# Cross-attention and mixture-of-experts layer: the first batch's head rebuilt, query rows placed through DRAM

## The chip, the cores and the metric

The kernel runs on one core of one Trainium2 chip. The metric is the device time of one execution in microseconds. The execution that the hardware profiler recorded is one of its own; its time and its span stand beside the timed runs below.

## The reference, cut to what matters

One layer, with B = 4 batches of S = 256 rows, width D = 128, KV = 1601 keys, 16 heads of 8, E = 8 experts of width F = 512 of which each row takes 2:

```python
def attention(q, kv, mask):                       # q = layernorm(x), kv = ctx_1024
    qh, kh, vh = split_heads(q @ Wq + bq), split_heads(kv @ Wk + bk), split_heads(kv @ Wv + bv)
    scores = einsum('bhqd,bhkd->bhqk', qh, kh) / sqrt(128) + mask * -1e9     # mask: 4 x 1 x 256 x 1601
    out = einsum('bhqk,bhkd->bhqd', softmax(scores), vh)
    return merge_heads(out) @ Wo + bo

x = x + attention(layernorm(x), ctx_1024, mask)
n = layernorm(x)
comb = top-2 softmax of cosine(n @ Wp.T, sim_matrix) / temperature
x = x + sum_e comb[e] * (gelu(n @ W1[e] + b1[e]) @ W2[e] + b2[e])
```

## The kernel before, in words

Scores are computed transposed, keys on the partitions, in bf16 with three parts each for query and key. The six products of parts that count are laid as rows of one contraction: `kstack` holds the key parts (and rows of ones), `qstack` the query parts (and a shift for each query, so that the exponent stays in range); two heads of a pair stand on the lower and the upper 64 partitions. These rows are put in place by DMA: `stack_keys` (L379, issued by SP; one DMA for each head and part, 12 for each head group `hg`), `place_shift` (L398, SP) and the loop at L510 to L520 (issued by POOL: 96 DMAs for all four batches at once, from the parts `qpart`, which lie in SBUF).

The work is written out by hand for each engine and ordered by semaphores. It has a head (the list `before`, L82): bias columns, ctx transposed (`ctxT`), keys (`kT`), x normalised and transposed (`xnT0`), queries (`q`) for all batches, the shift, all values (`v`) of batch 0, and three mask steps. Each entry is a step that PE carries out into a PSUM bank and DVE or ACT reads (`misc_step`; `by_act` says which of the two). In the head DVE also splits queries (L962 to L968) and, with ACT, keys (`key_extremes`, `split_keys_first`) into their parts.

Then come four batches of 52 slots: four head groups times 13 blocks of 128 keys (the last has 65). In a slot PE computes one score tile of 128 keys x 4 heads x 256 queries (L665), DVE adds the mask (`add_mask`, L1109) into one of nine buffers, ACT takes the exponential two slots later (L831), and PE multiplies with the values some slots later (L716). Two PSUM buffers hold scores, so PE runs at most two slots ahead of DVE. The lists `first_batch` and `during` say in which slot a further step is done (mask transposes, the next batch's ctx, k and v, the last batch's output and gate); the feed-forward units of the batch before are spread over the slots too (L737, L747). PE, ACT and DVE each go through the same slots in order.

SP issues its DMAs in this order: ctx of batch 0, weights and biases, masks 0 to 2 (MB = 3 buffers of two key blocks each, `load_mask`), key rows of head group 0, shift rows, masks 3 to 6, ctx of batch 1, key rows of the other groups; then `w1`, `w2` (once the queries, which lie in its last columns as `qs`, are read), and for each next batch its first MB masks, key rows of group 0, a further ctx, shift rows, the other masks and key rows.

POOL makes the constants, writes the ones rows of `kstack` by memset (L460), raises variances to -1/2 (`rstd`), sends the query rows, adds `bo` to x, raises the norms of `sim` (L529), and for each next batch splits the keys (`split_keys`) and the shift. DVE's `norm_sim` and `scale_sim` stand in slots 12 and 25 of batch 0; the second waits for L529.

Of the kernel before, what the change touches and what calls it, by code (L numbers as in the profile page):

```python
# [24 lines left out]
P = 128  # L25
# [28 lines left out]
def layer(nc, x, ctx_kv, mask, Wq, bq, Wk, bk, Wv, bv, Wo, bo, Wp, sim, temp, W1, b1, W2, b2, out):  # L54
# [10 lines left out]
    QDMAS = 4 * len(TERMS)  # L65
# [5 lines left out]
    NT = B * TT  # L71
    FC = F // P
# [6 lines left out]
    MB = 3  # L79


    before = [("bias", 0, 0)] + [("ctxT", 0, i) for i in range(NK4)] + [("kT", 0, i) for i in range(NK4)] + \  # L82
        [("xnT0", 0, i) for i in range(NT // 4)] + [("q", 0, i) for i in range(B * S // BANK)] + \
        [("shift", 0, 0)] + [("v", 0, i) for i in range(NK4)] + [("maskT", 0, i) for i in range(MB)]
# [4 lines left out]
                   (26, "simT", 0, 0), (28, "WpT", 0, 0), (30, "WpSim", 0, 0)]  # L89
# [10 lines left out]
    def by_act(step):  # L100
        return step[0] in SCALAR_KINDS
# [52 lines left out]
    taken_at = {g + 1: n // NCH for g, tiles in values_in.items() for n in tiles if n % NCH == NCH - 1}  # L154

    with ExitStack() as ctx:
# [99 lines left out]
        def attempt(ctx, exact):  # L256
# [101 lines left out]
            def _(sp):  # L358
                def load_ctx(b):
                    full = (NCH - 1) * P  # L360
                    if b > 0:
# [956 lines left out]
```

## Time and profile before

| | us |
|---|---|
| median of 3 runs | 475.14 |
| lowest, highest | 475.03, 476.55 |
| the profiled execution | 479.72 |
| its span, first to last instruction | 478.1 |
| first DVE add of a mask (slot 0 of batch 0) | 51.79 |
| DVE add of slot 48 of batch 0 | 122.62 |

The profile is of one execution, with a mean granted TensorE clock of 0.926 of 2.4 GHz. Engines are PE (TensorE), PEld (its weight loads), DVE (VectorE), ACT (ScalarE), POOL (GpSimd) and SP. A row of the timeline has start, length, engine, line, operation, output <- input, count, and in brackets how long the engine sat idle before it and what ended that. The length of a row with a count runs from the first start to the last end.

### The profile page before, as it was taken

How to read it: one execution, taken by the hardware profiler on the slowest of the kernel's cores; microseconds unless marked ns; L12 is line 12 of the kernel's file. 1: busy time of each engine (PE TensorE's matmuls, PEld its weight loads, DVE VectorE, ACT ScalarE, POOL GpSimd, SP SyncE). 2: the span in 40 equal slices, each digit the busy share in tenths (PEclk: the TensorE clock that was granted, in tenths of full speed). 3: DMA queues.
4: the chain of work that ended last, by engine and by line, in shares of the span. 5: the costliest groups of instructions: out<-in, count | busy, mean ns of one | idle time of the engine just before them, and what ended most of it. 6: DMA issues, size and time to landing. Idle time of an engine off the chain costs nothing.

```text
span 478.1 us, 9551 instructions
## 1 busy us (share of the span) xinstructions
PE 395.9 (83%) x3686; PEld 224.3 (47%) x3686; DVE 368.0 (77%) x590; ACT 309.8 (65%) x382; POOL 122.8 (26%) x221
## 2 busy tenths in 40 slices
PE   0816698677887979999998979999979799988793
PEld 0505333223343535554663535655635465356683
DVE  3394589899599697988977889889887888955432
ACT  1402587688587587578975796588956866773250
POOL 9279998480000016400000129000000000001000
PEclk9967579899799897999998989999989799999998
DMA  7023754924434000233332000224400000000000
GB/s 219 0 44 59 204 100 88 369 59 110 118 67 106 1 1 2 49 99 84 67 66 69 1 1 8 49 72 75 75 20 2 1 1 1 2 0 13 0 1 18
DMA packets 27697, 27.78 MB, mean 58 GB/s; under 512 B 6022, under 2 KB 21756, under 8 KB 27644
## 3 DMA queue, kind: packets, MB, share of 16 engines
q1 hardware_dynamic: 22492, 24.58, 21.1%
q0 software_dynamic: 3072, 1.59, 1.8%
q10 hardware_dynamic: 2080, 0.93, 0.7%
q8 instruction: 30, 0.49, 0.4%
q14 instruction: 23, 0.19, 0.1%
HBM read 15.04 MB, written 0.52 MB: 33 GB/s over the span
## 4 chain that ended last, share of the span: by engine, by line
PE 64%; DVE 19%; issue 7%; SPq 3%; ACT 3%; POOL 2%; DMA 1%; DVEq 0%; POOLq 0%; ACTq 0%
PE pv L716 16%; PE ffn L747 13%; PE score L665 10%; PE ffn L737 10%; DVE tiles L1109 9%; PE misc L600 3%; PE misc L584 2%; POOL kstack L461 2%; PE misc L591 2%; SPq L403 2%; DVE kmax L927 1%; DVE hid L1178 1%; DMA mask_nat<-in_mask_Bx1xSxS_ff_dram 1%; SPq L394 1%; PE misc L580 1%
## 5 line engine op out<-in xcount | busy, mean ns | idle before, releaser
L1109 DVE TENSOR_TENSOR tiles<-score,maskT 128x1024 f32<-128x1024 f32 (+1 forms) x208 | 248.5, 1217 | 32.0 <-PE score L665 20.4
L831 ACT ACTIVATE tiles<-tiles 128x1024 f32<-128x1024 f32 (+1 forms) x208 | 210.4, 1052 | 27.0 <-DVE tiles L1109 25.1
L716 PE MATMUL pv<-tiles,vals 128*9 128x256 f32 (+1 forms) x1664 | 117.0, 402 | 0.1
L665 PE MATMUL score<-qstack,kstack 51*128 51x256 bf16 (+1 forms) x832 | 85.8, 290 | 10.3 <-DVE tiles L1109 9.9
L747 PE MATMUL ffn<-w,hid 128*128 128x128 f32 x512 | 68.5, 287 | 2.1 <-DVE xs L1195 1.3
L737 PE MATMUL ffn<-xn2T,w 128*128 128x256 f32 x256 | 66.8, 397 | 1.6 <-DVE hid L1178 1.5
L747 PEld LDWEIGHTS ffn<-w,hid 128*128 128x128 f32 x512 | 63.0, 198 | 8.9 <-issue 5.7
L665 PEld LDWEIGHTS score<-qstack,kstack 51*128 51x128 bf16 (+1 forms) x832 | 25.5, 97 | 77.4 <-issue 39.7
L716 PEld LDWEIGHTS pv<-tiles,vals 128*9 128x9 f32 (+1 forms) x1664 | 36.2, 92 | 48.9 <-issue 24.7
L535 POOL TENSOR_TENSOR rstd<-var_eps,minus_half 128x2 f32<-128x2 f32 x4 | 2.8, 707 | 214.1 <-DVE var_eps L1029 214.1
L518 POOL DMA_DIRECT2D qstack<-hid x96 | 52.4, 555 | 12.0 <-DVE hid L962 12.0
L737 PEld LDWEIGHTS ffn<-xn2T,w 128*128 128x128 f32 x256 | 45.2, 192 | 15.0 <-issue 6.5
L840 ACT ACTIVATE hid<-ffn,bias_cols 128x256 f32<-128x256 f32 x48 | 20.2, 471 | 37.1 <-PE ffn L737 35.9
L1195 DVE SCALAR_TENSOR_TENSOR xs<-ffn,comb,xs 128x128 f32<-128x128 f32 x64 | 22.3, 348 | 24.2 <-PE ffn L747 23.3
L851 ACT ACTIVATE hid<-hid 128x1024 f32<-128x1024 f32 x32 | 31.8, 1048 | 3.4 <-DVE hid L1178 2.8
L1178 DVE TENSOR_TENSOR hid<-ffn,bias_cols 128x512 f32<-128x512 f32 x40 | 26.9, 686 | 7.8 <-PE ffn L737 7.3
L600 PE MATMUL misc<-ident,mask_nat 128*128 128x128 f32 (+1 forms) x92 | 17.7, 318 | 12.8 <-DMA mask_nat<-in_mask_Bx1xSxS_ff_dram 10.3
L817 ACT ACTIVATE maskT<-misc 128x512 f32<-128x512 f32 (+1 forms) x25 | 14.0, 559 | 20.7 <-PE misc L600 20.7
L485 POOL TENSOR_TENSOR kT<-kT,kpart 128x128 f32<-128x128 f32 (+1 forms) x39 | 14.9, 421 | 23.0 <-DVE ub L936 23.0
L600 PEld LDWEIGHTS misc<-ident,mask_nat 128*128 128x128 f32 (+1 forms) x92 | 11.6, 158 | 18.7 <-issue 12.8
L809 ACT ACTIVATE kT<-misc,bias_cols 128x512 f32<-128x512 f32 (+1 forms) x13 | 7.8, 601 | 16.5 <-PE misc L584 16.5
L492 POOL TENSOR_TENSOR kpart<-kT,kpart 128x128 bf16<-128x128 f32 (+1 forms) x39 | 14.9, 421 | 0.2
(162 smaller groups left out, 280.3 us busy)
## 6 DMA issues: line engine op xcount, KB each, us to landing
mask_nat<-in_mask_Bx1xSxS_ff_dram SPq DMA_DIRECT2D x24, 256.0 KB, 3.2
kstack<-kpart SPq DMA_DIRECT2D x64, 75.0 KB
kstack<-kpart SPq DMA_DIRECT2D x64, 50.0 KB
ctx_nat<-in_ctx_dram SPq DMA_DIRECT2D x4, 768.0 KB
w<-in_L_ffn_W_dram SPq DMA_DIRECT2D x1, 2048.0 KB, 9.3
kstack<-kpart SPq DMA_DIRECT2D x64, 25.0 KB
qstack<-hid POOLq DMA_DIRECT2D x96, 16.0 KB, 2.3
xs<-in_x_dram ACTq DMA_DIRECT2D x1, 512.0 KB, 7.3
```

What stands on the lines that cost most here:

```text
L518: pool.dma_start(qstack[row:row + times * (HD - 1) + 1:times, :, pair], qpart[qp][head * HD:(head + 1) * HD, :].rearrange("d (b s) -> d b ...
L600: last = nc.tensor.transpose(misc[0:k, at:at + P], mask_nat[:, n4 % MB, t, j * P:j * P + k], ident[:, :])
L665: last = nc.tensor.matmul(to[0:k, a * BANK + j * S:a * BANK + (j + 1) * S], kstack[rt, pair, ch * P:ch * P + k], qstack[rt, b, pair], star ...
L716: last = nc.tensor.matmul(pv[32 * j:32 * j + HD + 1, 0:S], vals[0:k, ch, 4 * hg + j, :], tiles[0:k, g % NB, at:at + S], start=(ch == 0), s ...
L737: last = nc.tensor.matmul(bank[:, j * S:(j + 1) * S], w1[:, h * HALF + e, c * P:(c + 1) * P], xn2T[:, :], start=True, stop=True)
L747: last = nc.tensor.matmul(bank[:, 0:D], hid[:, e * FC + c, part * P:(part + 1) * P], w2[:, (h * HALF + e) * FC + c, :], start=(c == 0), st ...
L831: nc.scalar.activation(tiles[0:k, g % NB, :], tiles[0:k, g % NB, :], ACT.Exp).then_inc(exp_done, 1)
L840: last = nc.scalar.activation(hid[:, c, :], ffn[(b * UNITS + place[unit]) % 2][:, j * S:(j + 1) * S], ACT.Identity, bias=bias_cols[:, k:k ...
L851: nc.scalar.activation(layer_e, layer_e, ACT.Gelu).then_inc(gelu_done, 1)
L1109: return nc.vector.tensor_tensor(tiles[0:k, buffer, :].rearrange("p (h s) -> p h s", h=4), scores[0:k, :].rearrange("p (h s) -> p h s", h= ...
L1178: nc.vector.tensor_tensor(hid[:, e * FC + 2 * part:e * FC + 2 * part + 2, :], ffn[(b * UNITS + place[unit]) % 2][:, :].rearrange("p (c s) ...
L1195: nc.vector.scalar_tensor_tensor(out=xs[:, n2, :], in0=ffn[n % 2][:, 0:D], scalar=comb[:, t, g_e:g_e + 1], in1=xs[:, n2, :], op0=ALU.mult, ...
```

## The change

Batch 0 is prepared alone, in blocks of 512 keys, and the rest of the queries is moved into the slots of batch 0.

- x of batch 0 is loaded first, the rest behind it; ctx comes in four DMAs with a semaphore each; the biases stand first on SP's queue; six weights (`bo`, `b2`, `sim`, `Wp`, `Wo`, temperature) are loaded by POOL instead of ACT.
- The ones rows come from a small memset (3 x 1601 bf16) and two DMAs of POOL.
- `first_keys` splits each block of k as soon as it is there: ACT writes the first part straight from PSUM (`k0_done`), DVE subtracts it, ACT writes the second part (`second_part`), DVE the third, one block later. The next batches' `split_keys` on POOL stays.
- Query parts of 256 columns (batch 0) are split in the head, of 768 columns (batches 1 to 3) one instruction group at a time in slots 15 to 18. `send_queries` writes each part to DRAM with one DMA and reads the rows back with two DMAs for each of the six products, in two calls.
- A shift part goes to both row halves in one DMA. MB is 5 instead of 3. v 1 to 3 are in slots 3, 6 and 8 as for the other batches; `norm_sim`, `scale_sim`, `simT`, `WpT` and `WpSim` some slots later.

```diff
-    MB = 3
-    before = [("bias", 0, 0)] + [("ctxT", 0, i) for i in range(NK4)] + [("kT", 0, i) for i in range(NK4)] + \
-        [("xnT0", 0, i) for i in range(NT // 4)] + [("q", 0, i) for i in range(B * S // BANK)] + \
-        [("shift", 0, 0)] + [("v", 0, i) for i in range(NK4)] + [("maskT", 0, i) for i in range(MB)]
+    QTILES = [(0, TT), (TT, 3 * TT), (3 * TT, NT)]
+    MB = 5
+    before = [("ctxT", 0, 0), ("ctxT", 0, 1), ("bias", 0, 0), ("kT", 0, 0), ("ctxT", 0, 2), ("xnT0", 0, 0), ("kT", 0, 1),
+              ("ctxT", 0, 3), ("q", 0, 0), ("kT", 0, 2), ("kT", 0, 3), ("maskT", 0, 0), ("shift", 0, 0),
+              ("maskT", 0, 1), ("v", 0, 0), ("maskT", 0, 2)]
     first_batch = [(0, "maskT", 0, 3), (1, "maskT", 0, 4), (2, "maskT", 0, 5), (4, "maskT", 0, 6),
-                   (26, "simT", 0, 0), (28, "WpT", 0, 0), (30, "WpSim", 0, 0)]
+                   (5, "xnT0", 0, 1), (9, "xnT0", 0, 2), (11, "q", 0, 1), (13, "q", 0, 2),
+                   (29, "simT", 0, 0), (31, "WpT", 0, 0), (33, "WpSim", 0, 0)]
...
-                            sp.wait_ge(*((kcopy_done, kp + 1) if kp < PARTS - 1 else (ksplit_done, 1)))
+                            sp.wait_ge(*((k0_done, NK4), (k1_done, NK4), (ksplit_done, 1))[kp])
...
-                        for a in range(2):
-                            row = RT * a + i
-                            sp.dma_start(qstack[row:row + 1, b], shift_part[i][a:H:2, :]).then_inc(shift_in, 16)
+                        sp.dma_start(qstack[i:i + RT + 1:RT, b], shift_part[i][:, :]).then_inc(shift_in, 16)
...
-                for a in range(2):
-                    nc.gpsimd.memset(kstack_flat[RT * a:RT * a + PARTS, :].bitcast(U32),
-                                     0x3F803F80).then_inc(consts, 1)
-                pool.wait_ge(consts, 3)
+                link(nc.gpsimd.memset(ones, 1.0))
+                for a in range(2):
+                    pool.dma_start(kstack[RT * a:RT * a + PARTS, :, :], each_row(ones, PAIRS)).then_inc(ones_in, 16)
...
+                for dst, src in ((bo_all[:, :], rows(bo, P)), (b2_rows[:, :], b2), (sim_rows[:, :], sim), (wp[:, :], Wp),
+                                 (wo[:, :], Wo), (tiny[:, 0:1], bass.AP(temp.tensor, temp.offset, [[0, P], [1, 1]]))):
+                    pool.dma_start(dst, src).then_inc(wrest_in, 16)
+                def send_queries(b0, b1, first):
+                    for qp in range(PARTS):
+                        pool.wait_ge(qsplit_done, first + qp + 1)
+                        pool.dma_start(q_dram[qp, b0:b1].rearrange("b p s -> p b s"),
+                                       qpart[qp][:, b0 * S:b1 * S].rearrange("p (b s) -> p b s", s=S)
+                                       ).then_inc(q_out[first + qp], 16)
+                    for qp, kp in sorted((qp, kp) for kp, qp in TERMS):
+                        pool.wait_ge(q_out[first + qp], 16)
+                        times = PARTS - kp
+                        for a in range(2):
+                            row = RT * a + ROW0[kp] + qp
+                            heads = q_dram[qp, b0, a * HD:(a + 1) * HD, :]
+                            heads = bass.AP(heads.tensor, heads.offset,
+                                            [list(heads.ap[0]), [2 * HD * S, PAIRS * (b1 - b0)], list(heads.ap[1])])
+                            pool.dma_start(qstack[row:row + times * (HD - 1) + 1:times, b0:b1].rearrange("d b p s -> d (b p) s"), heads
+                                           ).then_inc(qs_in[min(b0, 1)], 16)
...
-                for hg in range(HG):
-                    for qp, kp in sorted((qp, kp) for kp, qp in TERMS):
-                        pool.wait_ge(qsplit_done, qp + 1)
-                        times = PARTS - kp
-                        for head in range(HG * hg, HG * hg + HG):
...
+                send_queries(0, 1, 0)
+                pool.wait_ge(ve_ready, 2)
+                nc.gpsimd.tensor_tensor(rstd[:, TT:NT], var_eps[:, TT:NT], minus_half[:, TT:NT],
+                                        ALU.pow).then_inc(rstd_ready, 1)
...
+                send_queries(1, B, PARTS)
                 pool.wait_ge(sq_pool, 1)
                 nc.gpsimd.tensor_tensor(tiny[0:E, 3:4], tiny[0:E, 2:3], minus_half[0:E, 0:1],
                                         ALU.pow).then_inc(rsim_ready, 1)
...
+                def first_keys(i, bank):
+                    k0, k1 = i * BANK, min((i + 1) * BANK, KV)
+                    dve.wait_ge(k0_done, i + 1)
+                    nc.vector.scalar_tensor_tensor(out=kT[:, k0:k1], in0=bank[:, 0:k1 - k0],
+                                                   scalar=bias_cols[:, EF + 1:EF + 2], in1=kpart[0][:, k0:k1],
+                                                   op0=ALU.add, op1=ALU.subtract).then_inc(krest_done, 1)
...
+                    link(nc.vector.tensor_reduce(kmax4[:, i:i + 1], kpart[0][:, k0:k1], AX_X, ALU.max,
+                                                 apply_absolute_value=True))
...
+                    for j in [i - 1] * (i > 0) + [i] * (i == NK4 - 1):
+                        dve.wait_ge(k1_done, j + 1)
+                        k0, k1 = j * BANK, min((j + 1) * BANK, KV)
+                        link(nc.vector.tensor_tensor(kpart[2][:, k0:k1], kT[:, k0:k1], kpart[1][:, k0:k1], ALU.subtract))
...
                     if kind == "v" and i == 0:
-                        dve.wait_ge(w_in, 16 * 8)
...
+                        dve.wait_ge(x_in, 16)
+                        norm_first(TT, NT, 2)
+                        scale_first(TT, NT, 2)
+                        dve.wait_ge(w_in, 16 * 2)
...
-                        if b == 0 and slot == 12:
+                        if b == 0 and slot == 24:
                             norm_sim()
-                        if b == 0 and slot == 25:
+                        if b == 0 and REST_SLOT <= slot <= REST_SLOT + PARTS:
...
+                            split_queries(1, B, PARTS, slot - REST_SLOT)
+                        if b == 0 and slot == 27:
                             scale_sim()
```

## Rows read from the trace of the kernel before

**Rows 1.** Page, part 1: busy us (share of the span) xinstructions.

```profile
PE 395.9 (83%) x3686; PEld 224.3 (47%) x3686; DVE 368.0 (77%) x590; ACT 309.8 (65%) x382; POOL 122.8 (26%) x221
```

**Rows 2.** Stretches: from:to, length, busy us of PE, PEld, DVE, ACT, POOL; clock, DMA.

```profile
0.00:51.80 51.80, 20.60 (x82) 14.13 (x82) 25.63 (x56) 10.72 (x15) 38.59 (x60) 0.84 0.37 92
51.80:67.30 15.50, 13.86 (x101) 5.27 (x102) 13.16 (x12) 11.25 (x14) 15.50 (x30) 0.55 0.60 145
67.30:119.00 51.70, 40.46 (x473) 15.08 (x470) 48.88 (x64) 41.34 (x47) 30.22 (x57) 0.97 0.55 153
```

**Rows 3.** Timeline of the head, POOL, PE and DVE: the memset and what ends with it.

```profile
1.80 10.91 POOL L461 MEMSET kstack<- 3x6404 uint32 x2
12.86 0.29 PE L565 MATMUL misc<-ident,bias_rows 34*128 34x34 f32 x1 [12.86 <-POOL kstack L461]
10.36 2.38 DVE L1220 TENSOR_SCALAR var_eps<-moments 128x8 f32<-128x8 f32 x1
```

**Rows 4.** Arrival of x in the timeline, and one stretch (last column GB/s).

```profile
8.14 1.65 DVE L1213 BATCH_NORM_STATS2 stats<-xs 128x6 f32<-128x128 f32 x8 [6.17 <-DMA xs<-in_x_dram]
4.00:5.00 1.00, 0.00 (x0) 0.00 (x0) 0.00 (x0) 0.00 (x0) 1.00 (x1) 1.00 1.15 347
```

**Rows 5.** Timeline of the head: durations of its operations on PE, ACT, DVE, POOL.

```profile
16.79 3.75 PE L584 MATMUL score<-ctxT,wk 128*128 128x512 f32 x4 [0.79 <-ACT ctxT L800]
38.87 3.39 PE L591 MATMUL ffn<-wv,ctxT 128*128 128x128 f32 x16
20.58 0.69 ACT L809 ACTIVATE kT<-score,bias_cols 128x512 f32<-128x512 f32 x1 [1.02 <-PE score L584]
15.26 2.14 DVE L1226 TENSOR_SCALAR hid<-xs,moments,rstd 128x128 f32<-128x128 f32 x8 [1.63 <-POOL rstd L473]
26.15 0.69 DVE L962 CAST hid<-w 128x1024 bf16<-128x1024 f32 x1
26.88 1.23 DVE L964 TENSOR_TENSOR hid<-w,hid 128x1024 f32<-128x1024 f32 x1
31.14 2.38 DVE L927 TENSOR_REDUCE kmax<-kT 128x1 f32<-128x512 f32 x4
41.46 0.67 DVE L976 TENSOR_TENSOR vals<-ffn,bv_all 128x512 f32<-128x512 f32 x1
13.47 1.68 POOL L473 TENSOR_TENSOR rstd<-var_eps,minus_half 128x8 f32<-128x8 f32 x1
```

**Rows 6.** SP's issues: key rows of 16 and 8 rows (chain of waits), then shift rows.

```profile
37.98 0.68 SPq L394
42.19 0.62 SPq L394
42.85 4.05 SPq L403 DMA_DIRECT2D qstack<-shift_part  x6
```

**Rows 7.** Timeline at slot 0 of batch 0.

```profile
50.06 1.09 PE L600 MATMUL misc<-ident,mask_nat 128*128 128x128 f32 x4 [6.28 <-DMA mask_nat<-in_mask_Bx1xSxS_ff_dram]
51.79 1.23 DVE L1109 TENSOR_TENSOR tiles<-score,maskT 128x1024 f32<-128x1024 f32 x1 [8.61 <-ACT maskT L817]
```

**Rows 8.** POOL's query DMAs (ns min/median/max); output DMAs, last column us to landing.

```profile
L518 POOL DMA_DIRECT2D qstack<-hid x96: 544/547/1046, 27.2 to 79.0; - x96
out_dram<-xs SPq DMA_DIRECT2D x4, 128.0 KB, 2.2
```

**Rows 9.** Timeline of batch 0: slot 17, split of batch 1's keys, its stacking, slot 48.

```profile
75.45 2.35 DVE L1109 TENSOR_TENSOR tiles<-score,maskT 128x1024 f32<-128x1024 f32 x2 [0.59 <-PE score L665]
92.14 4.96 POOL L485 TENSOR_TENSOR kT<-kT,kpart 128x128 f32<-128x128 f32 x13 [5.99 <-DVE ub L936]
103.81 8.82 SPq L394 DMA_DIRECT2D kstack<-kpart  x12
120.95 1.09 PE L600 MATMUL misc<-ident,mask_nat 128*128 128x128 f32 x4 [4.01 <-DMA mask_nat<-in_mask_Bx1xSxS_ff_dram]
122.62 1.22 DVE L1109 TENSOR_TENSOR tiles<-score,maskT 128x1024 f32<-128x1024 f32 x1 [3.51 <-PE score L665]
```

More of the change, by code:

```diff
@@ L71, in layer @@
     NT = B * TT
+    QTILES = [(0, TT), (TT, 3 * TT), (3 * TT, NT)]
+    REST_SLOT = 15
     FC = F // P
@@ L100, in by_act @@
     def by_act(step):
+        if step[1] == 0 and step[0] in ("kT", "xnT0", "q"):
+            return step[0] != "kT" and step[2] > 0
         return step[0] in SCALAR_KINDS
@@ new lines, in split_queries @@
+                def split_queries(b0, b1, first, part):
+                    cols = slice(b0 * S, b1 * S)
+                    if part == 0:
+                        nc.vector.tensor_copy(qpart[0][:, cols], qs[:, cols]).then_inc(qsplit_done, 1)
+                    elif part == 1:
+                        dve.wait_ge(qsplit_done, first + 1)
+                        link(nc.vector.tensor_tensor(qrest[:, cols], qs[:, cols], qpart[0][:, cols], ALU.subtract))
+                        nc.vector.tensor_copy(qpart[1][:, cols], qrest[:, cols]).then_inc(qsplit_done, 1)
+                    elif part == 2:
+                        dve.wait_ge(qsplit_done, first + 2)
+                        nc.vector.tensor_tensor(qpart[2][:, cols], qrest[:, cols], qpart[1][:, cols],
+                                                ALU.subtract).then_inc(qsplit_done, 1)
+                    else:
+                        nc.vector.scalar_tensor_tensor(out=qabs[:, cols], in0=qs[:, cols], scalar=-1.0, in1=qs[:, cols],
+                                                       op0=ALU.mult, op1=ALU.max).then_inc(qabs_done, 1)
@@ L970, in misc_step @@
+                        dve.wait_ge(dve_took, by_vector[number["bias", 0, 0]])
+                        nc.vector.tensor_scalar(qs[:, 0:S], misc[:, 0:S], INV_SQRT_D, bias_cols[:, EF:EF + 1],
+                                                ALU.mult, ALU.add).then_inc(dve_took, 1)
+                        dve.wait_ge(dve_took, by_vector[n])
+                        for part in range(PARTS + 1):
+                            split_queries(0, 1, 0, part)
                     elif kind == "v":
@@ new lines, in scale_first @@
+                def scale_first(n0, n1, nth):
+                    dve.wait_ge(rstd_ready, nth)
+                    for n in range(n0, n1):
+                        nc.vector.tensor_scalar(xn1[:, n * D:(n + 1) * D], xs[:, n, :], moments[:, n, 0:1],
+                                                rstd[:, n:n + 1], ALU.subtract, ALU.mult).then_inc(xn1_ready, 1)
+                dve.wait_ge(x0_in, 16)
+                norm_first(0, TT, 1)
+                dve.wait_ge(consts, 1)
+                link(nc.vector.tensor_scalar(negblk[:, :].rearrange("p (a j) -> p a j", a=2),
+                                             blk[:, :].rearrange("p (j a) -> p a j", a=2), -1.0, None, ALU.mult))
@@ L1228, in _ @@
                 for n, (kind, b, i) in enumerate(before):
-                    if kind == "shift":
-                        for part in range(NK4):
-                            key_extremes(0, part)
-                        split_keys_first()
+                    if kind == "kT" and i == 0:
+                        scale_first(0, TT, 1)
                     if kind == "v" and i == 0:
-                        dve.wait_ge(w_in, 16 * 8)
-                    if n > 0:
-                        misc_step(n, kind, b, i)
```

204 lines of the change are left out of this document (109 added, 95 removed).

## The prediction

> **What bounds the kernel now.** I read the page first. PE is busy 83% and DVE 77% of the span [rows 1], but a share says nothing of a stage, so next the table of stretches [rows 2]. From 0 to 51.80 us no score has been added to a mask: PE works 20.60 of 51.80 us, DVE 25.63. This head is a chain of hand-overs, bound by none. From 51.80 to 119 DVE works 13.16 + 48.88 of 67.2 us: the first batch is DVE's (a slot is one add of some 1.22 us), except up to 67.3, where the granted clock is 0.55, mostly the lower level (1.2 GHz), and PE works 13.86 of 15.50. The later batches are not touched and keep their lengths.
>
> Then the timeline of the head. PE starts at 12.86, released by POOL's memset of the ones rows, which takes 10.91; a DVE instruction on 8 columns takes 2.38 and ends with the memset [rows 3]. Loads are no cause: x is there at 8.14 and DMA moves some 350 GB/s at 5 us [rows 4]. At the end SP issues twelve key rows at 0.62 to 0.68 us, six shift rows in 4.05, and only then masks 3 to 6 [rows 6]; PE waits 6.28 for mask 3, and DVE's first add, the end of the head, starts at 51.79 [rows 7].
>
> Last the end of batch 0. PE waits 4.01 for mask 3 of batch 1, behind that batch's shift rows on SP, and DVE loses 3.51 [rows 9].
>
> **The change, part by part.** All times before are of the profiled execution (479.72 us, span 478.1); the sum is carried to the median, 475.14, as a difference, since all its terms are differences.
>
> *Start.* The memset leaves PE's way: ident is ready by 2 us. What PE now waits for is data. Ahead of wk stand x and three weights (704 KB) on ACT's queue and biases, ctx and wk (0.9 MB) on SP's: 1.6 MB at about 0.3 MB/us from 3 us on [rows 4], so wk lands near 8.5 (7.5 to 10). The six other weights go to POOL at about 7 us, before it has queries to send; nothing reads them before slot 12.
>
> *Keys and queries by blocks.* At the lower clock a block of k takes PE 1.9 (3.75 for two), ACT 0.69 to read it, DVE 0.67 to subtract and 0.7 for the maximum [rows 5]. kT 0 runs 8.5 to 10.4 and ACT has its first part at 11.1. From there DVE has in order: three blocks and a rest, 4.5; third parts, 2.2; xnT and q of 256 columns, 0.8; the split, a quarter of the 1024-column rows (0.69 cast, 1.23 subtract), 1.6; maximum and bound, 0.6; gaps, 0.8. That is 10.5 us, with 1.2 of waiting for kT 1. So the query parts are out at 17.0, 17.7 and 18.1, the keys split at 22.8 and the shift rows by 25. ACT and PE run beside it.
>
> *SP.* It can send first key parts at 18.0: 12 x 0.72 with gaps gives 26.6, three shift DMAs (each now both row halves) 2.0 more: 28.6, landed by 30.8 (2.2, as the writes of the output land [rows 8]). Masks 3 and 4 are already in. This alone would give a first add at 31.5.
>
> *POOL.* Here lies the unknown. Before, a query DMA moves 32 runs of 512 B and costs 0.547 us of POOL [rows 8], 96 of them. After, for batch 0, three writes of 128 runs and twelve reads of 64; for the rest, writes of 384 and reads of 192. No row shows POOL with so many. Low end: 0.547 whatever the runs. High end: in proportion, 17 ns a run (2.2, 1.09, 6.6 and 3.3 us). SP's key DMAs cost 0.62 with 8 rows and 0.68 with 16 [rows 6], some 4 to 8 ns a row on a large fixed part; I add 4 ns for each run past 32: 0.95, 0.68, 2.0 and 1.22 us. Then: writes from 17.0 to 19.9; the first has landed by 20.2 (0.95 and 2.2); twelve reads to 28.4.
>
> Behind this POOL has the rstd of the other six tiles (6/8 of 1.68: 1.3 us [rows 5]), for which DVE waits with all that is queued on it, v 0 and slot 0 first. 29.7; six scalings at 0.27 [rows 5], 31.4; v 0, 32.1; PE then does mask step 3 and the score, 1.7. **First add at 33.8 instead of 51.79: 18.0 us saved** (20.0 with the low end, 9.7 with the high: 17.0 + 6.6 + 13.1 + 5.4 = 42.1; loads 1.5 later take 1.5 off).
>
> Of the prices that only a page gives: the Trainium skill (DMA: Bandwidth & Descriptors, Anatomy of one DMA — SWDGE path) calls descriptor generation small, with many emitted before a further cost shows. By it the low end holds and the sum gains 2 us; no run here shows it. Against the change speaks the Trainium skill's SBUF — State Buffer (SBUF: two separate sides, the "DVE blocks DMA" trap): GpSimd can't write descriptors while DVE copies in a two-port mode. The 96 query DMAs stand at a median of 547 ns and a longest of 1046 beside DVE's casts and adds [rows 8], so here that is worth under 1 us, which is inside the range.
>
> *Batch 0, added work.* Splitting 768 columns is moved into slots 15 to 18, where DVE is the bound: 2 x 0.52 + 3 x 0.92 = 3.8 us in full. v 1 to 3 move to slots 3, 6 and 8: 1.6 us of DVE; with xnT and q for the rest, in slots 5 to 13, PE gets 8 x 0.21 (3.39 for 16 [rows 5]) twice and 1.05, 0.5, 1.9, 0.9. Where the clock is low up to slot 11, PE is the fuller engine [rows 2] and pays up to 5.3; if the clock rises sooner, DVE's 2.3 idle us there cover the 1.6. I take 2.7. **Sum 6.5 lost** (3.8 to 9.1).
>
> *Queries of the rest.* POOL sends them between slot 15 and its next deadline. The nearest are DVE's scale_sim in slot 27, which waits for a power that POOL does only afterwards, and the key split of batch 1, which starts with the bound of slot 26. Before, slot 17 is at 75.45 and POOL's subtraction starts at 92.14, 16.7 later [rows 9]; with the last split part and norm_sim moved in between it is 18, and scale_sim 20.4. Writes end at slot 17 + 3.0, reads at + 17.6, the power at + 18.2. Nothing waits, by 2 us; that cover is thin.
>
> *End of batch 0.* With five buffers masks 3 and 4 of batch 1 are loaded long before, and the 3.51 of DVE go. The clock, which fell after that wait, costs the slots behind some 1.5 more. What is late next are batch 1's shift rows and mask 5, in slot 52: from POOL's subtraction 11.7, stacking 8.9 (11.7 after it at 103.81 [rows 9]), ctx now in four issues 2.3, shift 2.0, mask 3: 28 us, while slot 52 is 33 away. **5.0 saved** (3.5 to 6).
>
> Sum: -18.0 + 6.5 - 5.0 = -16.5. 479.72 would become 463.2, and the median 475.14 becomes **458.6 us**.
>
> **The rivals.** (A) POOL's DMAs cost 0.547 whatever the runs: the first add comes at 31.8, 20.0 saved, 456.6. For it: SP's price hardly moves with rows; against: POOL makes its runs in software, and only one shape is shown. (B) The price follows the runs. Then the first add comes at 42.1, and POOL is through with the rest at slot 17 + 57: three writes of 6.6 and twelve reads of 3.3. DVE stands at scale_sim from + 20.4, with every later add behind it: 37 us. -9.7 + 6.5 + 37 - 5 = +29, 504 us. It turns slower than before from about 2.2 us for a read of 192 runs, where the stall is 14. For it: nothing but 0.547 / 32; against: a fixed part has to be in 0.547. (C) The head ends some 5 us later than I think, since loads share engines or PE, ACT and DVE wait for each other more often, or the stall at slot 48 only moves to slot 52: either is worth 5 us, 463 to 464, both together 469. (D) It does not bring what it seems to: a read price near 2.2, gain and stall cancel, 475.
>
> **How the numbers follow.** Forecast 0.57 (455 to 462), A 0.17, C 0.15, D 0.03, B 0.08. About 0.3% can be told from no change here. Faster 0.57 + 0.17 + 0.15 = 0.89, same 0.03, slower 0.08. The range leaves out B, D and the far part of C: 453 (first add 31.8, 3.8 lost, 6 saved) to 468.
>
> **What would show it.** The first row of the score on PE near 33 us; POOL's DMA rows in three groups near 0.7, 1.0 and 1.2 to 2.0 us; four query-split instructions among slots 15 to 18; no wait of DVE at scale_sim; no wait of PE for a mask near slot 48. It is wrong if those DMA rows are above 2 us, if PE's first transposes start after 9 us, or if a score at slot 52 waits for the shift.

## The result, and the profile after

| | before | after |
|---|---|---|
| median of 4 runs, us | 475.08 | 469.01 |
| lowest, highest | 473.74, 476.55 | 468.41, 470.48 |
| ratio, 95% interval | | 0.9876 [0.9839, 0.9914] |
| profiled execution, its span | 479.72, 478.1 | 468.72, 467.1 |

The changed kernel is faster by 6.1 us, of a forecast of 16.5; the time lies 1 us above the range. The profiled execution of before is 4.6 us slower than its median, so below the changed kernel is set against a second profile of the unchanged one (run `b_again`, 473.98 us, span 472.3), and the first profile, on which the prediction rests, stands beside it.

The head first, on PE, in the changed kernel (start, length, engine, line, operation, count, idle time before it and what ended that):

```profile
12.86 0.29 PE L591 MATMUL ffn<-ident,bias_rows 34*128 34x34 f32 x1 [3.51 <-issue]
...
36.56 1.09 PE L633 MATMUL misc<-ident,mask_nat 128*128 128x128 f32 x4 [4.95 <-DVE vals L1047]
...
41.94 2.08 PE L624 MATMUL misc<-wv,ctxT 128*128 128x128 f32 x8
...
72.67 0.66 PE L650 MATMUL misc<-ident,osum 128*128 128x128 f32 x2 [2.90 <-DVE osum L1241]
73.81 1.90 PE L750 MATMUL pv<-tiles,vals 128*9 128x256 f32 x16
75.63 2.08 PE L617 MATMUL misc<-ctxT,wk 128*128 128x512 f32 x2
```

The first row waits, without a releaser that the trace names. By the code it waits for the three bias loads and wk, of which wk stands last on SP's queue, behind ctx: the keys start at 13 us, and not at 8.5. The other rows come up again below. DVE in the same kernel:

```profile
34.12 1.63 DVE L1300 TENSOR_SCALAR hid<-xs,moments,rstd 128x128 f32<-128x128 f32 x6 [2.18 <-POOL rstd L545]
38.28 1.22 DVE L1181 TENSOR_TENSOR tiles<-score,maskT 128x1024 f32<-128x1024 f32 x1 [1.94 <-issue]
...
66.65 0.95 DVE L991 TENSOR_TENSOR hid<-w,hid 128x768 f32<-128x768 f32 x1
67.63 0.56 DVE L992 CAST hid<-hid 128x768 bf16<-128x768 f32 x1
...
69.24 0.95 DVE L995 TENSOR_TENSOR hid<-hid 128x768 bf16<-128x768 f32 x1
...
78.29 2.35 DVE L1181 TENSOR_TENSOR tiles<-score,maskT 128x1024 f32<-128x1024 f32 x2 [2.21 <-PE score L699]
```

The first add is at 38.28, where [rows 7] had 51.79 (and the second profile of before 49.48). What became of it is seen when the start of the mask add is read off slot by slot, in us:

| slot | before, first profile | before, second profile | after |
|---|---|---|---|
| 0 | 51.79 | 49.48 | 38.28 |
| 6 | 59.87 | 57.56 | 50.48 |
| 15 | 72.51 | 69.07 | 63.90 |
| 20 | 80.47 | 77.03 | 74.86 |
| 21 | 82.10 | 78.66 | 78.29 |
| 26 | 90.50 | 87.06 | 86.62 |
| 47 | 117.89 | 116.25 | 114.02 |
| 51 | 129.58 | 124.91 | 120.08 |
| end of span | 478.1 | 472.3 | 467.1 |

Against the second profile the head ends 11.2 us earlier, and 10.8 of it are gone by slot 21: 6.0 between slots 0 and 15 (25.62 where before has 19.59), 4.8 between slots 15 and 21 (14.39 for 9.59). So the head, the largest part of the change, brings almost nothing at slot 26 (0.4 us; against the first profile 3.9). From slot 47 to 51, where batch 1's masks come, after takes 6.06, before 8.66 and 11.69. The 1.8 us between slots 26 and 47 (27.40 for 29.19) are not the change's: the first profile of before has 27.39 there, and the second has a stretch at a lower clock (0.66 from 97 to 102 us). `six_on_act` and `oT_22` below take 29.4 and 29.3 there too, with nothing changed in these slots.

### The profile page after: what moved, and what is told of

Read it like the earlier page. It is cut to its first block, busy times and chain, and to the rows that moved or that the text cites. A ratio compares the mean times of both kernels' runs of the same rounds, so it can differ in the third digit from the quotient of the medians.

```text
span 467.1 us, 9519 instructions
## 1 busy us (share of the span) xinstructions
PE 395.8 (85%) x3688; PEld 226.2 (48%) x3688; DVE 366.3 (78%) x601; ACT 310.9 (67%) x389; POOL 84.2 (18%) x163
## 4 chain that ended last, share of the span: by engine, by line
PE 64%; DVE 19%; issue 6%; ACT 2%; DVEq 0%; ACTq 0%
PE pv L750 16%; PE ffn L781 14%; PE ffn L771 10%; PE score L699 10%; DVE tiles L1181 9%; PE misc L624 3%; PE misc L633 3%; PE misc L617 2%; DVE hid L1250 1%; PE misc L611 1%; DVE kmax L1005 1%; DVE vals L1047 1%; PE misc L650 1%; PE misc L681 1%; ACT hid L896 1%
## 5 line engine op out<-in xcount | busy, mean ns | idle before, releaser
L750 PE MATMUL pv<-tiles,vals 128*9 128x256 f32 (+1 forms) x1664 | 114.6, 395 | 0.1
L699 PE MATMUL score<-qstack,kstack 51*128 51x256 bf16 (+1 forms) x832 | 85.1, 288 | 10.8 <-DVE tiles L1181 10.6
L781 PE MATMUL ffn<-w,hid 128*128 128x128 f32 x512 | 70.3, 292 | 2.1 <-DVE xs L1267 1.3
L781 PEld LDWEIGHTS ffn<-w,hid 128*128 128x128 f32 x512 | 64.8, 202 | 8.8 <-issue 5.6
L699 PEld LDWEIGHTS score<-qstack,kstack 51*128 51x128 bf16 (+1 forms) x832 | 25.4, 97 | 74.5 <-issue 40.0
L1267 DVE SCALAR_TENSOR_TENSOR xs<-ffn,comb,xs 128x128 f32<-128x128 f32 x64 | 22.3, 348 | 25.3 <-PE ffn L781 24.4
L624 PE MATMUL misc<-wv,ctxT 128*128 128x128 f32 (+1 forms) x104 | 17.9, 319 | 0.5 <-DVE vals L1047 0.2
L624 PEld LDWEIGHTS misc<-wv,ctxT 128*128 128x128 f32 (+1 forms) x104 | 15.0, 219 | 4.9 <-ACT maskT L873 3.2
```

What stands on the lines that cost most here:

```text
L624: last = nc.tensor.matmul(misc[0:k, j * P:(j + 1) * P], ctxT[:, c * P:c * P + k], wv[:, :], start=True, stop=True)
L699: last = nc.tensor.matmul(to[0:k, a * BANK + j * S:a * BANK + (j + 1) * S], kstack[rt, pair, ch * P:ch * P + k], qstack[rt, b, pair], star ...
L750: last = nc.tensor.matmul(pv[32 * j:32 * j + HD + 1, 0:S], vals[0:k, ch, 4 * hg + j, :], tiles[0:k, g % NB, at:at + S], start=(ch == 0), s ...
L781: last = nc.tensor.matmul(bank[:, 0:D], hid[:, e * FC + c, part * P:(part + 1) * P], w2[:, (h * HALF + e) * FC + c, :], start=(c == 0), st ...
L1267: nc.vector.scalar_tensor_tensor(out=xs[:, n2, :], in0=ffn[n % 2][:, 0:D], scalar=comb[:, t, g_e:g_e + 1], in1=xs[:, n2, :], op0=ALU.mult, ...
```

## The experiments

In each kernel only what its diff shows is different, from the changed kernel unless before is named. Ratios are to the kernel before, run beside it.

| run | median us | ratio, 95% interval | add of slot 0 | slot 15 | slot 21 | slot 26 | slot 51 |
|---|---|---|---|---|---|---|---|
| after | 469.01 | 0.9876 [0.9839, 0.9914] | 38.28 | 63.90 | 78.29 | 86.62 | 120.08 |
| `after_again` | 468.51 | 0.9863 [0.9823, 0.9904] | 38.27 | 63.63 | 78.01 | 86.34 | 119.65 |
| `six_on_act` | 470.10 | 0.9863 [0.9784, 0.9943] | 38.87 | 64.81 | 78.24 | 86.57 | 122.05 |
| `wk_first` | 467.81 | 0.9825 [0.9747, 0.9904] | 35.13 | 60.42 | 74.80 | 83.12 | 116.43 |
| `ones_late` | 465.88 | 0.9781 [0.9701, 0.9861] | 34.80 | 60.21 | 74.58 | 82.91 | 116.26 |
| `v_head` | 462.38 | 0.9716 [0.9643, 0.9789] | 35.98 | 57.33 | 71.71 | 80.03 | 113.34 |
| `oT_22` | 468.93 | 0.9869 [0.9787, 0.9950] | 36.83 | 62.41 | 74.98 | 83.88 | 119.23 |
| `split_short` | 464.77 | 0.9818 [0.9766, 0.9869] | 37.00 | 62.48 | 73.44 | 81.76 | 115.15 |
| `mb5_only` (before) | 470.07 | 0.9872 [0.9777, 0.9967] | 49.17 | 69.57 | 79.16 | 87.56 | 121.00 |
| `mb3` | 470.64 | 0.9890 [0.9813, 0.9967] | 37.61 | 62.91 | 77.29 | 85.61 | 122.07 |
| `all4` | 459.60 | 0.9675 [0.9635, 0.9716] | 33.54 | 54.96 | 68.12 | 77.98 | 110.97 |
| `all4_qabs` | 457.49 | 0.9635 [0.9595, 0.9676] | 32.85 | 53.11 | 64.86 | 74.63 | 108.16 |

**Before, once more**, unchanged.

> The kernel before, unchanged, for a second profile of it. The first one was of an execution of 479.72 us, 4.6 above its timed median. Theory: those 4.6 us lie behind 125 us, in stretches where PE is the bound and the granted clock is lower, and the first add (51.8 us) and the wait at slot 48 (3.5 us of DVE) stand as before. Rival: they lie in the head and batch 0, so that the difference of 11.0 us between the two profiles shrinks there and the change saved less in the head than 13.5 us.

Its first add is at 49.48. In PE's rows of the two profiles the same four matmuls of k stand at 3.75 [rows 5] and, here, at half of that:

```profile
16.79 1.96 PE L584 MATMUL score<-ctxT,wk 128*128 128x512 f32 x4 [0.79 <-ACT ctxT L800]
```

So 2.3 us of the 13.5 between the first profile's head and after's are a matter of which executions were recorded. The 1.9 that the prediction takes for a block of k is a price at the lower clock, here it is 1.0. The theory that the 4.6 us lie behind 125 us missed: at slot 51 the first profile is 4.7 behind the second, by 2.3 in the head, 1.1 from slot 0 to 26 and 3.0 from slot 47 to 51, less 1.8 between slots 26 and 47.

The changed kernel's head differs between recordings too. `after`, `after_again`, `mb3`, `oT_22` and `split_short` have the same head and the same arrival of wk (biases at 12.72 to 12.99), and their first adds lie between 36.83 and 38.28. So a head that ends up to 1.5 us sooner in a single profile is no effect of an edit by itself.

**Why wk comes late.** There are three suspects: SP's order (ctx ahead of wk), the six weights on POOL, and the two DMAs of ones rows, which POOL sends at 3.4 and 4.2 us. The table of 1 us stretches of the changed kernel (busy time and count of PE, PEld, DVE, ACT, POOL, then granted clock, DMA share, GB/s):

```profile
8.00:9.00 1.00, 1.00 (x6) 0.72 (x4) 0.00 (x0) 0.60 (x1) 1.00 (x3) 1.00 1.36 266
9.00:10.00 1.00, 0.34 (x2) 0.00 (x0) 0.00 (x0) 0.60 (x1) 0.63 (x2) 1.00 1.16 115
10.00:11.00 1.00, 0.00 (x0) 0.00 (x0) 0.00 (x0) 0.00 (x0) 0.00 (x0) 1.00 0.97 87
11.00:12.00 1.00, 0.00 (x0) 0.00 (x0) 0.00 (x0) 0.00 (x0) 0.00 (x0) 1.00 1.01 136
```

and a row of its DMA view from 8 to 12 us (issues, KB each, median us to landing):

```profile
kstack<-tiles POOLq DMA_DIRECT2D x2, 75.0 KB, 7.7
```

From 10 to 12 us every compute engine stands still. The DMA engines are taken in full from 9 us on, and yet they move 87 to 136 GB/s where [rows 4] had 347.

```diff
 # wk_first
-                load_ctx(0)
                 sp.dma_start(wk[:, :], Wk).then_inc(k_in, 16)
+                load_ctx(0)
 # six_on_act: the loop over bo_all, b2_rows, sim_rows, wp, wo, tiny, behind ACT's other loads
-                    pool.dma_start(dst, src).then_inc(wrest_in, 16)
+                    act.dma_start(dst, src).then_inc(wrest_in, 16)
 # ones_late: the two DMAs of ones rows, behind the six weights
+                pool.wait_ge(k_in, 16 * 4)
                 for a in range(2):
                     pool.dma_start(kstack[RT * a:RT * a + PARTS, :, :], each_row(ones, PAIRS)).then_inc(ones_in, 16)
```

> The changed kernel with the DMA of wk moved ahead of ctx on SP's queue. PE waited until 12.86 us for the semaphore that counts wk. Theory: wk was late only because it stood behind 820 KB of ctx; then bias and kT 0 start near 9.4, the first add comes at 34 to 35 us instead of 38.3, and the time is 465 to 466. Rival: all loads are slow between 9 and 12 us (87 to 136 GB/s with the DMA engines busy), so the wait moves to ctx 2 or 3; the first add stays at 37 to 38 and the time at 468 to 469.

> The changed kernel with the six other weights issued by ACT, as the kernel before does. Theory of queue order: more bytes stand beside ctx, wk comes no sooner, first add 38 to 39, 469 to 470. Rival: POOL's DMAs make the stretch from 9 to 12 us in which the DMA engines are busy and move only 87 to 136 GB/s; without them wk lands by 9 to 10, the first add comes at 35 to 36 and the time is 466 to 467.

> The changed kernel with the two copies of the ones rows issued after wk has landed instead of at 3.4 us. Their packets of 6404 bytes took 0.3 to 0.9 us each between 7 and 12 us, while 1024-byte packets of other queues took up to 190 ns instead of 48. Theory: these copies slow all loads; without them wk lands by 10 us, the first add comes at 35 to 36 and the time is 465.5 to 467. Rival: wk is late by its place behind ctx alone, and PE starts the keys at 12.5 or later as before: first add 38, 468 to 469.5.

The stretch from 10 to 11 us and then PE's bias row, first of `six_on_act`, then of `ones_late`:

```profile
10.00:11.00 1.00, 0.00 (x0) 0.00 (x0) 0.00 (x0) 0.00 (x0) 0.00 (x0) 1.00 1.00 117
```

```profile
13.43 0.29 PE L588 MATMUL ffn<-ident,bias_rows 34*128 34x34 f32 x1 [4.14 <-issue]
```

```profile
10.00:11.00 1.00, 1.00 (x2) 0.50 (x2) 0.72 (x4) 0.00 (x0) 0.96 (x2) 1.00 1.10 365
```

```profile
9.84 0.29 PE L592 MATMUL ffn<-ident,bias_rows 34*128 34x34 f32 x1 [0.80 <-issue]
```

In `wk_first`, PE in the same place:

```profile
10.03 1.08 PE L611 MATMUL ffn<-ident,ctx_nat 128*128 128x128 f32 x4 [1.48 <-DMA ctx_nat<-in_ctx_dram]
11.04 0.32 PE L591 MATMUL ffn<-ident,bias_rows 34*128 34x34 f32 x1
```

With the six weights on ACT the slow stretch stays, and wk comes no sooner. With the ones rows sent after wk has landed it is gone from there, the biases come 3.0 us earlier and the first add 3.5, and the time is the expected one. With wk ahead of ctx the slow stretch stays (104 GB/s from 9 to 10). The biases then no longer wait for wk, but PE waits 1.48 for the second block of ctx: biases at 11.04 and not at 9.4 as expected, first add at 35.13, and 467.81 instead of 465 to 466. So the slow stretch comes from the ones rows; SP's order decides whether it is wk or a block of ctx that is caught in it. The packet records agree. Those of the ones rows are of 6404 bytes and take 0.25 to 1.61 us (median 0.71; the expectation's 0.3 to 0.9 was too narrow). The 1024-byte packets of the other queue take a mean of 93 to 190 ns in each us from 8 to 12, where `ones_late` has 46 to 49.

**What takes 6 us from the first 15 slots.** In the changed kernel v 1 to 3 stand in slots 3, 6 and 8. Here they go back to the head, behind v 0, where PE waits 4.95 anyway, and DVE's scalings, which wait for POOL's `rstd`, go behind them.

```diff
-              ("maskT", 0, 1), ("v", 0, 0), ("maskT", 0, 2)]
+              ("maskT", 0, 1), ("v", 0, 0), ("v", 0, 1), ("v", 0, 2), ("v", 0, 3),
+              ("maskT", 0, 2)]
...
-                        scale_first(TT, NT, 2)
                         dve.wait_ge(w_in, 16 * 2)
                     misc_step(n, kind, b, i)
+                scale_first(TT, NT, 2)
```

> The changed kernel with v 1 to 3 of batch 0 back in the head, where PE waits 5 us and DVE 2.2 for POOL, and the scaling of x of the other batches behind them. Theory: in slots 3 to 8 PE is the bound at the lower clock and each v costs its 2.1 us there; in the head they cost nothing, so slots 0 to 8 take 3.5 to 4.5 us less, the first add comes 1 to 2.5 sooner, and the time is 464 to 466. Rival: the head grows by the v steps and DVE's adds set the slots: 468 to 470.

PE and DVE in the new head, then the stretches up to and behind the fall of the clock; below them the changed kernel's stretches from its first add on:

```profile
30.73 2.10 PE L625 MATMUL ffn<-wv,ctxT 128*128 128x128 f32 x16
...
34.44 1.63 DVE L1301 TENSOR_SCALAR hid<-xs,moments,rstd 128x128 f32<-128x128 f32 x6 [0.42 <-POOL rstd L546]
35.98 1.21 DVE L1182 TENSOR_TENSOR tiles<-score,maskT 128x1024 f32<-128x1024 f32 x1
```

```profile
30.70:41.00 10.30, 7.39 (x62) 5.02 (x60) 9.85 (x26) 5.07 (x8) 6.06 (x7) 0.98 0.64 173
41.00:47.80 6.80, 6.47 (x49) 1.72 (x48) 5.40 (x6) 5.34 (x8) 0.00 (x0) 0.52 0.35 64
```

```profile
38.30:52.00 13.70, 12.99 (x68) 7.24 (x68) 9.82 (x10) 8.11 (x11) 0.00 (x0) 0.51 0.49 104
52.00:66.00 14.00, 13.16 (x139) 5.28 (x138) 11.73 (x12) 11.46 (x16) 0.11 (x1) 1.00 0.43 74
```

Two things come together. The three steps cost nothing in the head: 16 matmuls of v take 2.10 there, where 8 took 2.08 at 41.94, and the first add is 2.3 earlier rather than later, since v no longer waits behind the scalings. (POOL's `rstd`, for which the scalings at the end of the head wait, is 0.3 later here than in the changed kernel, so this is not the difference between recordings.) And PE, which stood idle for 4.95 ahead of the first slots and then got the lower level (0.51, PE working 12.99 of 13.70), now goes into them busy, at the full level up to 41. Slots 0 to 6 take 6.81 us instead of 12.20; then the clock falls (0.52), and slots 6 to 9 take 4.90 instead of 3.92. At slot 26 the kernel is 6.6 ahead; the median falls by 6.1 to 6.6, to 462.38, below the expected 464 to 466. The run makes both edits at once, so it does not show which of the two keeps PE busy at the end of the head.

**What takes 4.8 us between slots 15 and 21.** It is either DVE's split of the later queries (0.55 + 0.95 + 0.56 + 0.95 + 0.95 = 3.96 us busy), or PE's wait of 2.90 for `osum`, behind which its matmuls run at the lower clock (16 matmuls of values 1.90, where they take 1.05 at the full level). The first edit moves the step that waits, the second shortens the split: the second and third parts of the queries of batches 1 to 3 are written as zeros, and not worked out.

```diff
 # oT_22
                    (5, "xnT0", 0, 1), (9, "xnT0", 0, 2), (11, "q", 0, 1), (13, "q", 0, 2),
+                   (22, "oT", 0, 0),
 # split_short, for the later queries
-  link(nc.vector.tensor_tensor(qrest[:, cols], qs[:, cols], qpart[0][:, cols], ALU.subtract))
-  nc.vector.tensor_copy(qpart[1][:, cols], qrest[:, cols]).then_inc(qsplit_done, 1)
+  nc.vector.memset(qpart[1][:, cols], 0.0).then_inc(qsplit_done, 1)
...
-  nc.vector.tensor_tensor(qpart[2][:, cols], qrest[:, cols], qpart[1][:, cols], ALU.subtract).then_inc(qsplit_done, 1)
+  nc.vector.memset(qpart[2][:, cols], 0.0).then_inc(qsplit_done, 1)
```

> The changed kernel with the first output transpose of batch 0 in slot 22 instead of 20. Theory: the query split in slots 15 to 18 makes DVE late for the copy that this transpose waits for, PE idles 2.9 us, the granted clock falls to 0.5 and DVE then waits 2.2 for a score; two slots later PE does not wait, the add of slot 22 comes 2 us sooner and the time is 466.5 to 467.5. Rival: DVE is the bound there anyway, and its own work sets slot 22: 468.5 to 469.5.

> The second and third part of the queries of batches 1 to 3 are written as zeros instead of being worked out, so those batches compute with one part of each query; the DMAs and waits stay. In the slots 16 and 17 two instructions of 0.95 us and one of 0.56 become two memsets of about 0.5 us each. Theory (between slots 15 and 21 the added time is first of all DVE's own work on the split): slots 15 to 19 fall from 8.5 us to about 7.0, slot 21 comes 1.5 earlier against slot 15 (12.9 instead of 14.4), and the time falls by about 1.5 us against the changed kernel, to some 467. Rival (PE bounds this stretch, its low clock and its two-slot lead, and the split only fills DVE's idle time): slot 15 to 21 stays within 0.4 us of 14.4, and the time stays near 468.5 to 469.

In `oT_22` PE still waits for `osum`, with the values of the next slot:

```profile
71.08 1.90 PE L751 MATMUL pv<-tiles,vals 128*9 128x256 f32 x16 [0.80 <-DVE osum L1242]
```

Slots 18 to 22 take 8.08 us (after 9.33, before 6.65): 1.25 saved of the 2 I expected. The median, 468.93, is that of the rival: the stretch between slots 26 and 47 takes 1.9 more here, and the 1.4 us of its earlier slots come from a head that ended sooner, as heads do from one recording to the next. In `split_short`, first DVE, then PE, then the stretch:

```profile
65.33 0.38 DVE L992 MEMSET hid<- 128x384 uint32 x1
```

```profile
69.62 0.41 PE L650 MATMUL misc<-ident,osum 128*128 128x128 f32 x2 [1.50 <-DVE osum L1247]
70.28 1.05 PE L750 MATMUL pv<-tiles,vals 128*9 128x256 f32 x16
```

```profile
73.00:80.50 7.50, 4.93 (x71) 2.12 (x74) 6.91 (x12) 6.60 (x8) 5.96 (x11) 1.00 1.06 294
```

The changed kernel's stretch of the same times:

```profile
73.00:80.50 7.50, 7.50 (x54) 2.31 (x52) 5.18 (x8) 2.76 (x5) 7.05 (x12) 0.59 0.89 247
```

DVE works 1.70 us less (0.95 + 0.56 + 0.95 less two memsets of 0.38), and slots 15 to 21 take 10.96 us instead of 14.39: 3.4 saved, twice the work taken out. PE waits 1.50 instead of 2.90, the clock stays up, and slot 20 to 21 takes 1.63 instead of 3.43. Of the 3.4, 1.6 are gone by slot 20, as much as was taken out; 1.8 go between slots 20 and 21, where the clock makes the difference. The expectation had 1.5 for all of it, its rival less than 0.4, and the median, 464.77, lies below both. The clock's part is not the same in every recording: in `six_on_act` PE waits the same 2.90, the lower level behind it is shorter, and slots 15 to 21 take 13.43, with slot 20 to 21 at 2.47.

**The mask buffers alone, and the change without them.**

```diff
 # mb5_only, from before; its head keeps three mask steps
-    MB = 3
+    MB = 5
...
-        [("shift", 0, 0)] + [("v", 0, i) for i in range(NK4)] + [("maskT", 0, i) for i in range(MB)]
+        [("shift", 0, 0)] + [("v", 0, i) for i in range(NK4)] + [("maskT", 0, i) for i in range(3)]
 # mb3, from after
-    MB = 5
+    MB = 3
```

> The kernel before with five mask buffers instead of three and nothing else. Theory: the wait for mask 3 of batch 1 at slot 48 goes and the clock stays up behind it, 5 us, and some 1 to 2 us of the wait for mask 3 at slot 0: 468 to 470, as much as the whole change brought in timed runs. Rival: the wait only moves to the shift rows and mask 5 of batch 1 in slot 52: 473 to 475.

> The changed kernel with three mask buffers instead of five. Theory: the head's gain is given back by slot 21 of batch 0, and what the change brings is the five buffers alone; without them the wait at slot 48 is back and the time is that of the kernel before within 1.5 us, 473 to 475. Rival: the head brings part of the gain, 470 to 472.

Five buffers alone give 470.07, three in the changed kernel 470.64, the whole change 469.01 and 468.51. PE at slot 48 of `mb3`, with three buffers, and of the changed kernel, with five:

```profile
114.71 0.63 PE L633 MATMUL misc<-ident,mask_nat 128*128 128x128 f32 x4 [2.79 <-DMA mask_nat<-in_mask_Bx1xSxS_ff_dram]
```

```profile
114.16 0.66 PE L633 MATMUL misc<-ident,mask_nat 128*128 128x128 f32 x4 [1.09 <-DVE onat L1086]
```

Slots 47 to 51 take 9.20 with three buffers and 6.06 with five in the changed kernel; in the kernel before they take 8.66 to 11.69 with three and 6.05 with five. By that five buffers are worth 3.1 us in the changed form and 2.6 to 5.6 in the form before, and the wait of PE for the mask is as forecast the thing that goes. What all the rest of the change is worth can be read at slot 47, ahead of that place: the changed head and slots get there at 112.87 (`mb3`) to 114.02 (`after`), `mb5_only` at 114.95, the two profiles of before at 116.25 and 117.89. So over `mb5_only`, which changes one number, head and moved work bring some 0.9 to 2.1 us. The times don't follow it so plainly: I had expected 473 to 475 of `mb3`, and it gains nearly as much as the rest. Against 475.08 the gains are 5.0 and 4.4 alone and 6.1 together; the intervals of these ratios are some 4 us wide to either side, and the head of before itself moved by 2.3 between two profiles, so by times alone this stays open.

**The changed kernel again, and four edits together**: `wk_first`, `ones_late`, `v_head` and `oT_22` in one; then the same with `qabs` (0.95 us of DVE, read only for the bound of slot 26; SP's load of `w2` waits for it too) taken in slot 22 instead of 18.

> The changed kernel, unchanged, timed beside the one with four edits. Expected: 468 to 470, ratio 0.985 to 0.99, and in the profile a first add between 37.5 and 38.5 us with slot 26 at 85.5 to 87, since only the arrival of wk differs from run to run.

> The changed kernel with the four single edits together: wk ahead of ctx, ones rows copied after wk has landed, v 1 to 3 of batch 0 in the head, first output transpose of batch 0 in slot 22. Theory: early loads (3.2 to 3.5 us, once, since both cure the same wait), v in the head (6.6 us) and the later transpose (1.2 us) are separate places and add up: first add at 32 to 33, slot 26 at 75 to 77, 457 to 459. Rival: an earlier head meets POOL's reads of the queries or the shift rows, which do not move with wk, so that the first add stays at 35 and the time at 461 to 462.

```diff
 # all4_qabs, from all4
+                        if b == 0 and slot == 22:
+                            split_queries(1, B, PARTS, PARTS)
-                        if b == 0 and REST_SLOT <= slot <= REST_SLOT + PARTS:
+                        if b == 0 and REST_SLOT <= slot < REST_SLOT + PARTS:
```

> The four edits together, and the absolute values of the later queries (0.95 us of DVE, read only for the bound of slot 26) are taken in slot 22 instead of 18. Theory (a DVE instruction ahead of the copy of osum in slot 18 makes PE wait, and what PE does behind the wait then runs at the lower clock): PE's wait ahead of the values of slot 19, 0.81 before, goes, slots 18 to 22 take about 7.3 us instead of 8.66, of which the 0.95 is then paid between 22 and 26 or hidden there; slot 26 comes 0.5 to 2 earlier at 76 to 77.5, and the time is 457.5 to 459.2. Rival (in this form the clock and the two-slot lead of PE no longer bind, and the instruction is only moved): slot 26 stays at 78.0, the time at 459.6.

`after_again` comes as expected. `all4` runs in 459.60 (459.36 to 459.91), about 9 us under the changed kernel; its first add is at 33.54, its slot 26 at 77.98, and all three lie a little beyond what was expected, so the single gains add up nearly, not in full. `all4_qabs` gets 457.49 (455.79 to 458.84), the fastest here, 17 us under before; the intervals of its ratio and of `all4`'s overlap, so the 2 us between the two are likely and not shown by times. PE ahead of the values of slot 19, in `all4` and then in `all4_qabs`:

```profile
63.64 1.90 PE L753 MATMUL pv<-tiles,vals 128*9 128x256 f32 x16 [0.81 <-DVE osum L1244]
```

```profile
60.59 0.61 PE L702 MATMUL score<-qstack,kstack 51*128 51x256 bf16 x4 [1.61 <-DVE tiles L1184]
61.13 1.89 PE L753 MATMUL pv<-tiles,vals 128*9 128x256 f32 x16
```

The wait is gone, and slots 18 to 22 take 7.27 instead of 8.66, as expected; slots 15 to 26 take 21.52 instead of 23.02, so 1.5 of the 3.4 us between them at slot 26 is this edit. The rest, a head 0.7 earlier and slots 0 to 15 1.2 shorter, lies ahead of it and is not explained by it: from 39.00 to 45.80 us the granted clock is 0.50 in `all4` and 1.00 in `all4_qabs`, with the same code there. The clock falls here too (1.89 for the values), after a wait of 1.61 for DVE's add: the wait for `osum` is not the only one. In `split_short` it stayed up behind a wait of 1.50, so the length of a wait alone does not tell whether the clock falls.

## Why the prediction was right or wrong

**Start: wrong, 4.4 us.** The step that failed is "1.6 MB at about 0.3 MB/us": wk was through at 12.9, not 8.5 (range to 10). The rate of [rows 4] held until 9 us, roughly, and then fell to a third. The change itself put the cause there: in place of the memset of 10.91 [rows 3] come two DMAs of three rows each, which the prediction does not price at all: no engine waits for them early. They took no engine's time, but that of the other transfers. By `ones_late` they are 3.0 of the 4.4; without them the keys start at 9.84, inside the range.

**The rest of the head: right.** From wk on I had 25.3 us (33.8 less 8.5); it took 25.4 (38.28 less 12.86). SP's key rows cost more, 0.89 a piece for 0.72 (twelve in 10.70), hidden behind POOL; POOL's reads cost less; the row from a query's write to its first read was longer. These cancel, so that it meets the forecast to the tenth is luck: the other recordings of this head take 24.0 to 25.3.

**POOL: rival A's end is right, B falls.** In the changed kernel:

```profile
22.23 0.61 POOL L494 DMA_DIRECT2D q_scratch<-hid  x1 [12.61 <-DVE hid L988]
23.02 1.07 POOL L494 DMA_DIRECT2D q_scratch<-hid  x2 [0.17 <-issue]
25.97 6.73 POOL L505 DMA_DIRECT2D qstack<-q_scratch  x12 [1.88 <-DMA q_scratch<-hid]
...
65.89 0.82 POOL L494 DMA_DIRECT2D q_scratch<-hid  x1 [27.72 <-DVE hid L988]
72.55 7.50 POOL L505 DMA_DIRECT2D qstack<-q_scratch  x12 [1.30 <-DMA q_scratch<-hid]
85.30 0.56 POOL L555 TENSOR_TENSOR tiny<-tiny,minus_half 8x1 f32<-8x1 f32 x1 [5.25 <-DVE tiny L1168]
```

A read of 64 runs costs 0.56 us, of 192 runs 0.62 (7.50 / 12), a write of 384 runs 0.82 at most: less than 1 ns a run on the 0.547 of [rows 8], where I took 4 ns and B 17. The Trainium skill (DMA: Bandwidth & Descriptors, Anatomy of one DMA — SWDGE path) had generation as a small cost; these rows agree. POOL waits 5.25 ahead of the power that I feared late: the cover I called thin was not needed. The write's landing is the term that varies. From the start of the first write to the first read I had 3.2 us (0.95 and 2.2); here it is 3.74, and in the other changed kernels 2.2 to 4.0. In `wk_first` it is 2.18:

```profile
19.68 0.61 POOL L494 DMA_DIRECT2D q_scratch<-hid  x1 [10.02 <-DVE hid L988]
21.86 6.75 POOL L505 DMA_DIRECT2D qstack<-q_scratch  x12 [0.33 <-DMA q_scratch<-hid]
```

This is also where heads of the same code part: `split_short` and `oT_22` have 2.19 and 2.72 there, and their first adds come 1.3 and 1.4 us before the changed kernel's.

**Added work of batch 0: the mechanism right, the size wrong.** Between slots 0 and 21 I had 6.5 us (3.8 to 9.1) and the trace shows 10.8. For slots 3 to 13 I took 2.7, with 5.3 as the end that holds if the clock is low; it was low (0.51), as [rows 2] has it in the same slots of before (0.55), and this took 6.0. So the step that failed is "I take 2.7": the end for a low clock was the one to take, and even that is passed. `v_head` shows what I overlooked: the head has idle time on PE and DVE that carries this work at no cost, and with it there PE comes into the slots busy and the clock stays up for the first of them. For the split I had its 3.8 us of DVE "in full", the trace has 4.8; in `split_short` the wait of PE for DVE turns out to be paid twice, once as the wait and once in the clock behind it.

**End of batch 0: the mechanism right, the size that of the first profile.** 5.0 saved was forecast (3.5 to 6); slots 47 to 51 are 5.6 shorter than in the first profile of before, but only 2.6 than in the second. No wait of PE for a mask or a shift is left in them, and `mb5_only` shows the buffers alone to be the cause.

**The sum.** 18.0 - 6.5 + 5.0 became, against the first profile of before, 13.5 - 9.6 + 5.6 = 9.5 at slot 51 (9.6 from slot 0 to 26, where 13.5 shrinks to the 3.9 between 90.50 and 86.62, and nothing lost or won from there to slot 47), and 11.0 at the end. Against the second profile it is 4.8 at slot 51 and 5.2 at the end, near the 6.1 of the medians. So a third step failed, the one before all others: "the sum is carried to the median, 475.14, as a difference". The difference was taken from an execution 4.6 us above its median, and of its excess over the second profile 2.3 us lay in the very head that the change replaces and 3.0 in the slots 47 to 51 whose wait it removes. Of the 10.4 us between forecast and result 5.5 are missing against the first profile itself (head 4.5, added work 3.1, less 2.1 gained from slot 47 on), and 4.9 come from carrying it over. That rests on one profile of a slow execution of before and one of an execution near its median. Rival C's head, 5 later, is what happened, together with a price of the added work beyond its upper end.

## What to carry to other kernels

Work taken out of a head and put into a loop is free only where the loop's fullest engine has room; find out first whether the head's own idle time would carry it. Here a wait of TensorE in a row of short steps cost the wait and, in most recordings, the clock behind it, so what stands ahead of a hand-over to it (here a 0.95 us instruction that nobody needs yet) is worth moving. A DMA for which nobody waits was not free either, while other loads filled the same engines. Before a sum is carried to the median, take a second profile: the terms may be those of the one execution. And try the cheapest part of a change alone: five buffers gave 470.07, the whole change 469.01.

## What the runs showed of the hardware

- Two DMAs of 75 KB in packets of 6404 bytes from three partitions took a median of 7.7 us to land, and the loads beside them moved 87 to 136 GB/s from 9 to 12 us; with the two sent after wk, the stretch from 10 to 11 moved 365.
- POOL's cost of sending a DMA hardly follows its runs: 0.56 us for 64, 0.62 for 192, 0.82 at most for 384. From such a write to the first read that waits for it took 2.2 to 4.0 us with the same code.
- After PE had waited 4.95 us the granted clock stood at the lower level (0.51) for the first slots although PE worked 12.99 of 13.70 us; in `v_head`, where PE came into them busy, it was 0.98 up to 41 us. In both a stretch at about half followed later, which moved some slots from one place to another without a change in the work.
